# Outputs of a quarter made two quarters later, behind the newer scores

## The diff under test

- `weigh(n - 2)` stands in quarter n between the scores and the late turns, where `weigh(n - 1)` stood behind the tasks of FIRST; only the last quarter's stays in its old place.
- `take_outputs` of a sequence (VectorE) moves from the end of quarter 4b to the middle of quarter 4b + 1, `split_outputs` (GpSimd) from the start of quarter 4b + 1 to that of 4b + 2; the output projection and all behind it, up to the recurrence, moves one quarter later.
- The turning of the normalised rows (`xt`) of the first six groups stands behind the values' projection in its quarter, where it stood ahead of it.
- `weigh` of a sequence's first quarter waits for the outputs of the sequence before to be taken, where it waited for those of the one before that.

```diff
--- before.py
+++ after.py
@@ -50,42 +50,41 @@
     for n in range(1, QUARTERS - 1):
         first[n].append(("k", n + 1))
     for g in range(len(GROUPS) - 3):
-        at = 8 * g + 9
+        at = 8 * g + 10
         a, b = GROUPS[g]
         second[at] += [("wo", g)]
-        second[at + 1] += [("xt", g)]
         second[at + 2] += [("xo", g)]
         second[at + 5] += [("st", a)]
         second[at + 8] += [("st", b)]
-    second[58] += [("xt", 6)]
-    second[59] += [("xo", 6)]
-    second[60] += [("st", 12)]
-    second[61] += [("wo", 7)]
-    second[62] += [("st", 13), ("xt", 7)]
-    second[63] += [("xo", 7)]
-    second[64] += [("st", 14)]
+    second[59] += [("xt", 6)]
+    second[60] += [("xo", 6)]
+    second[61] += [("st", 12)]
+    second[62] += [("wo", 7)]
+    second[63] += [("st", 13), ("xt", 7)]
+    second[64] += [("xo", 7), ("st", 14)]
     for n in range(1, QUARTERS):
         b, c = (n - 1) // 4 + 1, (n - 1) % 4
         if b < B:
             second[n].append(("v", (b, c)))
     for g in range(len(GROUPS) - 3):
-        at = 8 * g + 9
+        second[8 * g + 11] += [("xt", g)]
+    for g in range(len(GROUPS) - 3):
+        at = 8 * g + 10
         a, b = GROUPS[g]
 
         for i, (kind, t) in enumerate((("f", a), ("i", a), ("g", a), ("f", b), ("i", b), ("g", b))):
             second[at + 2 + i].append((kind, t))
     for n in range(8, QUARTERS - 3, 8):
-        second[n + 1].sort(key=lambda task: task[0] == "wo")
-    second[57] += [("wo", 6)]
-    second[58] += [("f", 12)]
-    first[59] += [("i", 12)]
-    second[59] += [("g", 12)]
-    second[60] += [("f", 13)]
-    first[61] += [("i", 13)]
-    second[61] += [("g", 13)]
-    second[62] += [("f", 14)]
-    first[63] += [("i", 14)]
-    second[63] += [("g", 14)]
+        second[n + 2].sort(key=lambda task: task[0] == "wo")
+    second[58] += [("wo", 6)]
+    second[59] += [("f", 12)]
+    first[60] += [("i", 12)]
+    second[60] += [("g", 12)]
+    second[61] += [("f", 13)]
+    first[62] += [("i", 13)]
+    second[62] += [("g", 13)]
+    second[63] += [("f", 14)]
+    first[64] += [("i", 14), ("g", 14)]
     second[65] += [("wo", 8), ("xt", 8), ("f", 15), ("i", 15), ("g", 15), ("xo", 8), ("st", 15), ("share", 0)]
     return first, second
 
@@ -322,8 +321,10 @@
                 split_x(1, k)
             for n in range(LAST):
                 b, quarter = n // 4, n % 4
-                if b and quarter == 1:
+                if b and quarter == 2 and b < B:
                     split_outputs(b - 1)
+                if n == LAST - 1:
+                    split_outputs(B - 1)
                 for kind, arg in SECOND[n - 1]:
                     if kind == "wo":
                         deviation(arg)
@@ -595,6 +596,8 @@
                     invert(4 * n + 1)
                 for task in FIRST[n]:
                     take(task)
+                if n > 4 and n % 4 == 1 and n < QUARTERS:
+                    take_outputs(n // 4 - 1)
                 if n < QUARTERS:
                     find_least(4 * n + 3)
                     invert(4 * n + 2)
@@ -607,8 +610,8 @@
                     split_weight(SPLIT_IN[n])
                 if n in (3, 4, 5):
                     bias_and_state(n - 3)
-                if n and n % 4 == 0:
-                    take_outputs(n // 4 - 1)
+                if n == QUARTERS:
+                    take_outputs(B - 1)
                 for task in SECOND[n]:
                     take(task)
                     if task == ("wo", len(GROUPS) - 1):
@@ -746,8 +749,8 @@
                 if n % 4 == 0:
                     for c in range(TC):
                         emptied_after(pe, ("v", (b, c)))
-                    if b >= 2:
-                        pe.wait_ge(out_taken, b - 1)
+                    if b:
+                        pe.wait_ge(out_taken, b)
                 for c in range(TC):
                     for j in range(PAIRS):
                         rows = slice(PAIR * j, PAIR * j + PAIR)
@@ -761,12 +764,14 @@
             for n in range(LAST):
                 if n < QUARTERS:
                     score(n)
+                if 2 <= n <= QUARTERS:
+                    weigh(n - 2)
                 if 1 <= n <= QUARTERS:
                     turn(4 * n - 2)
                     turn(4 * n - 1)
                 for task in FIRST[n]:
                     work_on(task)
-                if 1 <= n <= QUARTERS:
+                if n == QUARTERS:
                     weigh(n - 1)
                 if n < QUARTERS:
                     turn(4 * n)
```

## The program it belongs to

```python
q = _heads(x @ Wq, B, L, nh, hd)
...
out_short = _attention(q, k_s, v_s, decay_bias)
...
out_long = _attention(q, k_l, v_l, None)
alpha = jax.nn.sigmoid(mix_weight)
out = alpha * out_short + (1.0 - alpha) * out_long
...
x = _layernorm(x + _L0_attn_ref(x, ...))

def step(c, xt):
    ft = jax.nn.sigmoid(xt @ wf.T + c @ uf.T + bf)
    it = jax.nn.sigmoid(xt @ wi.T + c @ ui.T + bi)
    gt = jnp.tanh(xt @ wc.T + c @ uc.T + bc)
    c = ft * c + it * gt
    return (c, None)
c_final, _ = lax.scan(step, c0, x)
h = jnp.tanh(jnp.einsum('tbi,oi->tbo', x, wo) + c_final @ uo.T + bo)
...
x = _layernorm(x + h)
```

## Where the time went without the edit

| what | value |
|---|---|
| median of 3 executions | 618.62 us (617.7 to 618.83) |
| the profiled execution | 618.4 us; span of its slowest core 616.6 us |
| TensorE matmul busy | 560.3 us (91%) |
| VectorE busy | 403.6 us (65%) |
| ScalarE busy | 329.8 us (53%) |
| GpSimd busy | 299.0 us (48%) |
| chain that ended last | TensorE 86%, VectorE 7%, ScalarE 3% |
| granted TensorE clock, mean of the slowest core | 0.977 |

### One profiled run, no edit

How to read it: one execution, slowest core, us unless ns; L and a number is a source line. 1 busy time by engine, 2 the same in 40 slices (tenths; PEclk the granted TensorE clock), 3 DMA queues, 4 the chain that set the end, 5 groups by cost and what they waited for, 6 DMA issues and landing times.

```text
span 616.6 us, 13712 instructions; the slowest of 8 cores (614.0 to 616.6 us)
## 1 busy us (share of the span) xinstructions
PE 560.3 (91%) x5164; PEld 416.4 (68%) x5164; DVE 403.6 (65%) x1046; ACT 329.8 (53%) x816; POOL 299.0 (48%) x429
## 2 busy tenths in 40 slices
PE   3798898899989999899989999899989999899860
PEld 3565565677767777677767777677767777777650
DVE  2668787666676657666676657666676657656525
ACT  3475465555565545555565545555565545546415
POOL 3546464644555454644555454644555454434204
PEclk9999999999999999999999999999999999999975
DMA  7800401010101000010100000010101000000002
GB/s 211 232 3 1 103 1 37 1 36 1 35 2 36 2 6 31 2 35 2 35 1 35 3 2 35 2 36 1 37 1 36 1 1 3 2 1 1 2 1 69
DMA packets 10468, 16.62 MB, mean 27 GB/s; under 512 B 1250, under 2 KB 4642, under 8 KB 10404
## 3 DMA queue, kind: packets, MB, share of 16 engines
q1 hardware_dynamic: 10404, 15.74, 8.9%
HBM read 14.69 MB, written 1.05 MB: 26 GB/s over the span
## 4 chain that ended last, share of the span: by engine, by line
PE 86%; DVE 7%; ACT 3%; issue 2%; DMA 1%; POOL 0%; ACTq 0%; SPq 0%; POOLq 0%; DVEq 0%
PE work L652 42%; PE work L738 21%; PE out_ps L755 11%; PE scores_ps L729 10%; ACT probs L404 2%; PE work L705 1%; DMA xq_in<-in_xq 1%; PE work L712 1%; DVE x L511 1%; PE work L690 1%; DVE xq_l L459 1%; DVE vals L470 1%; DVE stats L632 1%; DVE xo L619 0%; DVE bias_rows L532 0%
## 5 line engine op out<-in xcount | busy, mean ns | idle before, releaser
L294 POOL TENSOR_SCALAR probs<-probs,inverse,small 128x512 f32<-128x512 f32 x256 | 197.1, 775 | 252.8 <-DVE inverse L562 252.1
L738 PEld LDWEIGHTS work<-ident_sb,probs 128*128 128x128 f32 x1024 | 108.9, 141 | 66.2 <-issue 62.1
L409 ACT ACTIVATE turned<-work 128x512 f32<-128x512 f32 x128 | 76.5, 598 | 128.7 <-PE work L738 128.6
L738 PE MATMUL work<-ident_sb,probs 128*128 128x128 f32 x1024 | 144.5, 281 | 0.1
L566 DVE COPY turned<-work 128x512 f32<-128x512 f32 x128 | 87.8, 686 | 40.6 <-PE work L738 40.6
L555 DVE CUSTOM_DVE_ANT_0 probs<-scores_ps,dist_sb 128x512 f32<-128x512 f32 x128 | 85.3, 684 | 16.8 <-PE scores_ps L729 16.8
L404 ACT ACTIVATE probs<-probs,least 128x512 f32<-128x512 f32 x128 | 91.1, 713 | 2.5 <-DVE least L555 2.5
L558 DVE TENSOR_REDUCE least<-scores_ps 128x1 f32<-128x512 f32 x128 | 83.5, 673 | 12.6 <-PE scores_ps L729 12.6
L404 ACT ACTIVATE probs<-scores_ps,least 128x512 f32<-128x512 f32 x128 | 87.1, 685 | 8.3 <-DVE least L558 8.3
L729 PE MATMUL scores_ps<-keys,q_pairs 32*128 32x512 f32 x512 | 73.0, 640 | 0.7 <-ACT keys L384 0.7
L389 ACT ACTIVATE gates<-work 64x256 f32<-64x256 f32 x48 | 18.1, 378 | 103.3 <-PE work L652 103.3
(11 more groups left out here) (130 smaller groups left out, 799.5 us busy)
## 6 DMA issues: line engine op xcount, KB each, us to landing
x_in<-in_xT SPq DMA_DIRECT2D x16, 512.0 KB, 3.6
xq_in<-in_xq SPq DMA_DIRECT2D x2, 512.0 KB, 7.2
x<-in_x_own SPq DMA_DIRECT2D x1, 896.0 KB, 6.2
out<-xo SPq DMA_DIRECT2D x7, 128.0 KB, 1.7
x<-in_uc SPq DMA_DIRECT2D x1, 768.0 KB, 9.7
xo<-in_wx SPq DMA_DIRECT2D x1, 768.0 KB, 12.1
raw<-in_wk SPq DMA_DIRECT2D x1, 512.0 KB, 8.6
raw<-in_wv SPq DMA_DIRECT2D x1, 512.0 KB, 8.4
```

Source lines behind the costliest of these rows:

```text
L294: pool.tensor_scalar(probs[:, u % P_RING, :], probs[:, u % P_RING, :], inverse[:, u % 8:u % 8 + 1], share, ALU.mult, ALU.mult).then_inc(no ...
L409: act.activation(turned[:, u % T_RING, :, :].rearrange("p c n -> p (c n)"), bank_of(("turn", u)), ACT.Copy).then_inc(emptied[BANKS["turn", ...
L738: last = pe.transpose(dst[:, P * c:P * c + P], probs[:, u % P_RING, P * c:P * c + P], ident_sb[:, :])
```

## A guess before measuring

TensorE, almost never idle, was taken to be tight against a chain through three other engines, so its order decides: 618.6 - 9 + 63 - 4 = 669 us, range 640 to 682 us.

## On the chip

Change in run time: +7.3%.

| kernel | median | ratio to the kernel before | 95% interval |
|---|---|---|---|
| before | 618.34 us (4 executions) | | |
| after | 663.36 us (4 executions, 663.13 to 663.67) | 1.0731 | 1.0717 to 1.0745 |

What follows compares the result with a forecast made beforehand.

Steps and rivals of the forecast that it cites:

- -9 us for the rows: Behind the six matmuls of a values' projection: TensorE's waits for VectorE's x, 9.3 us in all, should be gone, -9 us.
- +63 us for the outputs' place: Outputs between scores and late turns: TensorE stands still about 1.01 us a quarter, 62 quarters, +63 us.
- -4 us for the first quarters: First quarters, where weights are still split: part of the outputs' delay may be hidden, perhaps 4 us.
- the chain keeps its 3.9 us from the late turns to the second scaled tile: Late turns' start to second scaled tile: 3.92 us through other engines; the whole chain starts 1.01 us later.
- ScalarE's copy, first in its program order: Start of a quarter: ScalarE starts the first exponential only behind its copy of a late turn, so both start 1.01 us later.
- the end costs nothing more than its quarter's 1.0 us: End of the kernel: the sum counts 1.01 us for each quarter through the last, with no further term.
- a drain of the array of about 0.2 us a quarter: Between projection and outputs: if TensorE never waits, one drain saved beside the 9 us, about 598 us; faster by over 0.2%: 0.10.

## Afterwards

### Why the prediction was right, and where its terms were off

**The main cause.** The kernel became 45 us slower because the 32 output matmuls of a quarter, 1.0 us, were put between the scores and the two late turns. ScalarE and VectorE work in program order, and each stood at its copy of a late turned tile ahead of the new quarter's exponentials and reciprocals. Every step behind those copies, up to GpSimd's scaling of the tiles that TensorE needs next, came 1.0 us later, and TensorE stood idle behind the keys' projection. Two runs show it from both sides. With the outputs put back behind the keys' projection, and the two-quarter delay kept, the kernel took 615.1 us against 663.4. With TensorE's order kept as changed, but both copies moved behind the first exponentials and reciprocals, it took 622.2 us.

The Trainium skill, in TensorE: Matmul & The Clock Gate, under "Architectural detail: the array is 16× 32×32, not 1× 128×128", calls ScalarE and VectorE strict FIFO. The traces agree: in the kernel after ScalarE idled for 2.29 us ahead of its copy (325.46), although the least value for the exponential behind it was ready 0.9 us before the copy began.

**The sum.** The prediction added -9 us for the rows, +63 us for the outputs' place and -4 us for the first quarters, nothing for the later schedule, and came to 669 us. Taken one after the other in the runs, the rows' turning gave -9.3 us (609.2 us), the later schedule +5.9 us (615.1 us) and the outputs' place +48.3 us (663.4 us). The place, at +59 us, was counted 11 us too high, and 6 us of a cost that was left out hid half of that; so far the nearness of the total is luck, and the mechanism is not.

**That the rows' turning saves 9 us behind the values' projection.** Right. Alone in the kernel before it brought 9.3 us (609.2 us, against 618.5). The waits for x between 100 and 500 us shrank from 9.3 to 0.9 us.

**That the chain keeps its 3.9 us from the late turns to the second scaled tile, and costs 1.01 us a quarter.** Right in mechanism, and in size for an ordinary quarter. The chain took 3.81 us in the quarter read, and six of the eight quarters of a period grew by 0.96 to 1.05 us against the quarter of before that does the same tasks. Over quarters 12 to 55 the kernel lost 35.8 us; 44 x 1.01 us less five of the six waits for x (9.3 / 6 = 1.55 us each) are 36.7. Some of the 35.8 us is the price of the later schedule, though: with that schedule and the outputs behind the keys' projection the stage took 379.2 us, so that the place alone cost 38.3 us there, and not 44. Two of eight quarters grew by less against that run, one by 0.2 us (8.33 against 8.10) and one by 0.7 (9.98 against 9.31).

**That ScalarE's copy, first in its program order, is what ties the chain to the late turns.** Only half the story. With ScalarE's copy alone moved back the kernel still took 648.6 us, 14.8 less than changed; VectorE's copy, ahead of the reciprocals, held most of the rest. The prediction did not name it. Moving it as well brought a further 26.4 us.

**That the first quarters hide about 4 us.** Too small. Quarters 0 to 11 show no loss: they took 106.0 us against 108.0. Ten quarters of 1.01 us, less one wait for x and the 4 us, had made +4.5 us there. With the later schedule and the outputs behind the keys' projection they took 102.7 us. So the other parts of the change took 5.3 us out of these quarters, where one wait for x was counted (the first output projection, for one, moved from quarter 9 to 10), and the outputs' place cost 3.3 us of ten times 1.01: 0.8 to 0.9 us in quarters 2, 3, 7, 8 and 9, at most 0.2 in the others. What hides it in the others was not isolated, but for quarter 4: its 0.9 us less go with a granted clock that fell to 0.50 from 59 to 62 us in that run and in the kernel before, and not in the kernel after.

**That the end costs nothing more than its quarter's 1.0 us.** Wrong, and left out of the sum. From the scores of the last quarter to the end it takes 50.5 us, before 44.7. With the outputs back behind the keys' projection, and everything else as late as changed, it still takes 47.9 us; with the rows' turning alone moved it takes 44.8. So some 3 of the 5.8 us come with the later schedule, which by its lists leaves more of the outputs and of the recurrence behind the last scores. The quarters 56 to 62 grew by 5.1 us, where 7.1 us was counted. So 669 us was forecast and 663.4 us measured by a sum whose middle came out within 1 us, while its start was off by -6.5, quarters 56 to 62 by -2.0 and the end by +4.8 us.

**That, should the chain not hold TensorE, a drain of the array of about 0.2 us a quarter is saved and the kernel takes 598 us.** With the chain set free, by both copies moved back, ordinary quarters took 8.36 us against 8.48 to 8.52, a saving of about 0.14 us. Some 0.09 us of it stand at the switch: behind the last matmul of the keys' projection the next work starts 0.23 us later where it is a turn, and 0.32 where it is the outputs. The rest stands mostly in the early turns, whose second tile no longer comes late (0.85 instead of 0.89 to 0.92 us until the next matmul). The Trainium skill, in TensorEngine Tiling (Array Packing), under "Key Properties", says that changing the tiling mode drains TensorE. Before, the outputs' small tiles stood between two groups of full-size matmuls; in the new order they follow the scores' small tiles, which is one switch less, and the 0.09 us agree with it. Yet the same kernel lost more than this in the four other quarters of eight and at the end, and stood at 622.2 us, not at 598.

**The halves do not add up.** Moving the outputs alone cost 62 us (681.0 us), turning the rows later alone gained 9.3 us, and both together cost 45 us, not 53. Nearly all of the missing 8 us is the granted clock: with the outputs moved and the rows in their old place it fell to 0.50, that is 1.2 GHz, once in eight quarters, behind two waits in a row, and six matmuls 0.2 us further apart, six times over, are 7.2 us. The changed kernel, without the second wait, kept a granted clock of 1.00 from 120 to 540 us.

### What to carry to other kernels

A TensorE that is 98% busy in a stretch (133.8 of 137 us) can still sit on a chain through other engines: compare, quarter by quarter, when each operand is ready and when TensorE comes for it, before moving work that "only fills" another place. Work moved ahead of something that another engine's program order waits for delays everything behind that place in its queue, so either the work stays behind it, or the waiting copies move back in the other queues too; here the second way still took 622.2 us, no less than the kernel before. A small wait alone (here six of 1.5 us) is best removed by itself: that half of the change, alone, gave 9.3 us, and no run here was faster.

### What the runs showed of the hardware that was not expected

- With waits of 0.72 and 1.33 us in one quarter (outputs moved, rows turned in their old place) the granted clock fell from 1.00 to 0.50 for about 3 us, and matmuls of 512 columns started 0.43 instead of 0.23 us apart. With either wait alone (0.7 us in nearly every quarter of the kernel after, up to 1.6 us once in eight quarters of the kernel before) it stayed at 1.00. With the fall, turning the rows ahead of the values' projection made the quarter 2.8 us longer (11.1 against 8.3), and in the kernel before, without it, 1.4 us (8.9 against 7.5).
- VectorE's `gain`, an operation on two inputs of 64 x 256 that takes 0.42 us in the kernel before, took 1.35 us, with both copies moved back, while GpSimd's subtraction on 128 x 512 ran (284.96 to 286.23). The Trainium skill, in SBUF — State Buffer, under "Who interferes with whom", says that a VectorE instruction with two SBUF inputs contends with a GpSimd instruction that reads SBUF, and that the pair of ports which they share is an exclusive lock. The trace agrees: `gain` started 0.20 us after the subtraction and ended 0.28 us after it; with the outputs behind the keys' projection it started 0.87 us after it, took 0.67 us and again ended 0.28 us after it.
